# An audio tower layer on one core: x laid out feature first by the host and loaded straight into the convolution's operand

## The chip, the cores and the metric

The kernel runs on one core of one Trainium2 chip. The metric is the device time of one execution in microseconds. The kernel before takes 1429.96 us, the median of three runs (1429.06 to 1432.81).

## What is computed

64 sequences of 125 rows of 256 features go through a strided convolution, an attention block and a feed-forward block that itself holds an attention, a dense gated unit and a mixture of eight experts. What bears on the change is the start:

```
# x: (64, 125, 256); kernel 2, stride 2, one zero row of padding at the end
xb = pad(x).reshape(64, 63, 2, 256)
h  = einsum('btki,oik->bto', xb, conv_w) + conv_b + xb.mean(axis=2)
h  = layernorm(h) * ln_gamma + ln_beta
h  = h + attention(layernorm(h))        # 16 heads, causal
h  = h + ffn(layernorm(h))              # dense path (attention, gated unit) + top-2 of 8 experts
```

## The kernel before

The 64 sequences are cut into 8 groups of 8. A sequence has 63 convolved rows and gets a slot of 64, so that a group is four tiles of 128 rows (512 columns when turned). The kernel has two phases. The first runs the eight groups through convolution, attention, the dense path and the router, and sends every row to a buffer ordered by expert. The second, from about 1100 us, runs the experts over tiles of that buffer and joins the results. The change touches the first phase alone.

The first phase is a software pipeline over groups, written out by hand for each engine (`pipeline`, L227): `half(0, None)`, a loop of seven `half(g + 1, g)`, then `half(None, 7)`. In a loop pass the front part A (convolution, first attention) of group g + 1 is interleaved with the rear part B (second attention, gated unit) of group g. The engines wait for each other through semaphores; each engine's instructions run in the order written, so the order in `half` is the order of the work.

How x enters, before: SP loads a group's x with four transfers (`load_x`, L283) into `x_in`, two taps of 256 features side by side for every output row, 62 rows of each slot by one transfer and the last row by another; GpSimd has cleared the padding at the start (L389, L390). TensorE turns `x_in` in 16 transposes of 128 x 128 into PSUM banks 4 to 7 (`turn_x`, L722, which runs through the helper `turn` at L719); ScalarE copies chunks 0 and 2 and VectorE chunks 1 and 3 into `xT` (L594, L1328), the operand with the features on the partitions. `conv` (L732) multiplies it, tile by tile, with the weights `convw` (through `project`, L713: four chunks a tile, two matmul records each). The mean of the two taps is folded into `convw` once, by VectorE (L1094, `s_fold`). `xT` shares its buffer with `hidT`, the hidden units of the gated unit.

`turn_x` is the first thing that TensorE does in a pass. Before it, at the end of the pass before, stand `queries(1)`, `keys(1)` and `route`; after it `score(1, gb, 0)`, `values(1)` and the convolution of tile 0. In the loop it waits until the keys were copied (`s_k`), the logits read (`s_lgs`) and the scaled rows of an earlier group done (`s_rt`). A score needs the keys of one tile masked per head, `kM`, which GpSimd makes (`mask_keys`, L411, L419) from the copied keys; `before` (L1127) on VectorE then reduces the scores (L1133) and subtracts the maximum (L1135), ScalarE takes the exponent (L526) and copies the values `v` (L557), and TensorE turns the probabilities (L816).

At the start SP queues in this order: the identity, mask, `lower`, `colv`, `rowv`, `own`, the first x (after GpSimd's clearing), `convw`, the attention weights, the router, the three ffn weights and two small tables, then the second x once the first is turned. The four engines wait for all six first tables together (`s_w[0]`, 96). VectorE clears the two buffers `v`, sets their ones, makes the scales and the rounded identity and mask, and folds `convw` last.

## Time and profile before

| what | value |
|---|---|
| median of three runs | 1429.96 us (1429.06 to 1432.81) |
| span of the profiled execution, first to last instruction | 1425.1 us |
| own time of the profiled execution | not listed; the median is 4.9 us over the span |
| busy TensorE, VectorE, ScalarE, GpSimd | 85%, 52%, 32%, 31% of the span |
| mean granted clock of TensorE | 0.928 of full speed |
| loop passes of the first phase | seven, of 130 to 133 us |

The profile is one execution taken on the chip. Busy shares are means over stages with different limits; the chain of work that ended last and the timeline of a stage say what a stage waits for. A matmul's end is modelled.
### The profile page before, as it was taken

What the parts mean: (1) busy time and instruction counts of PE and PEld (TensorE: products, weight loads), DVE (VectorE), ACT (ScalarE), POOL (GpSimd) and SP (SyncE); (2) the same over time, 40 slices, a digit from 0 to 9 for tenths busy, and PEclk for the clock granted to TensorE, in tenths of its full rate; (3) what the DMA queues carried; (4) which work ended last, traced back from release to release, by engine and by line L of the source; (5) the groups of instructions that cost most, each with busy time, mean ns of one, the idle gap of its engine ahead of it and who ended that gap; (6) DMA issues with size and microseconds to landing.
All of it is one profiled execution on the core that took longest, in us unless ns stands there. A gap on an engine that the chain in (4) does not pass through costs nothing.

```text
span 1425.1 us, 22831 instructions
## 1 busy us (share of the span) xinstructions
PE 1215.9 (85%) x7296; PEld 953.1 (67%) x7297; DVE 736.0 (52%) x1782; ACT 449.4 (32%) x947; POOL 443.8 (31%) x428
## 2 busy tenths in 40 slices
PE   0587899989989998999899989989996889999940
PEld 0365777767776777777677767776775767777730
DVE  2343654465346445643653474447345356666647
ACT  0142332333232223323322323233222234444432
POOL 0052150324124231503150324224140733333333
PEclk9798899999998998999899989998997899999975
DMA  5300000100010000000000100000011313333336
GB/s 133 125 2 9 21 31 1 36 8 30 0 43 0 30 19 24 20 10 29 15 30 0 42 1 30 15 0 0 30 59 75 138 56 107 108 110 109 117 135 234
DMA packets 38427, 70.60 MB, mean 50 GB/s; under 512 B 5757, under 2 KB 28160, under 8 KB 36480
## 3 DMA queue, kind: packets, MB, share of 16 engines
q1 hardware_dynamic: 27552, 48.68, 10.8%
q0 software_dynamic: 6672, 17.45, 3.3%
q10 hardware_dynamic: 4176, 4.13, 0.9%
q8 instruction: 15, 0.25, 0.1%
q14 instruction: 12, 0.10, 0.0%
HBM read 43.81 MB, written 27.48 MB: 50 GB/s over the span
## 4 chain that ended last, share of the span: by engine, by line
PE 73%; DVE 10%; ACT 7%; issue 5%; DMA 2%; POOL 1%; SPq 1%; DVEq 0%; ACTq 0%; POOLq 0%
PE ps L713 20%; PE ps L799 8%; PE ps L877 6%; PE ps L868 4%; PE ps L1038 4%; PE ps L816 4%; PE ps L830 4%; PE ps L870 4%; PE ps L869 4%; PE ps L719 3%; PE ps L792 2%; DMA x_in<-in_x 2%; PE ps L1017 2%; PE ps L1015 2%; PE ps L1016 2%
## 5 line engine op out<-in xcount | busy, mean ns | idle before, releaser
L419 POOL TENSOR_TENSOR kM<-kT,colv 128x1024 f32<-128x1024 f32 x64 | 121.7, 1913 | 164.5 <-DVE kT L1154 75.0
L400 POOL TENSOR_TENSOR vare<-mv,epsv 128x4 f32<-128x4 f32 x24 | 4.8, 200 | 474.6 <-DVE mv L1114 474.6
L1133 DVE TENSOR_REDUCE mx<-ps 128x16 f32<-128x1024 f32 x64 | 78.3, 1224 | 114.5 <-PE ps L799 114.5
L1163 DVE SCALAR_TENSOR_TENSOR gate<-gate,ps 128x512 f32<-128x512 f32 x64 | 44.0, 688 | 177.5 <-ACT gate L572 177.5
L533 ACT ACTIVATE pT<-ps 128x512 f32<-128x512 f32 x128 | 76.5, 597 | 187.4 <-PE ps L816 187.4
L713 PE MATMUL ps<-nT,attnw 128*128 128x512 f32 x256 | 119.7, 618 | 8.4 <-ACT nT L538 8.4
L877 PE MATMUL ps<-w,xT 128*128 128x256 f32 x512 | 124.0, 385 | 0.4 <-DVE xT L1167 0.4
L799 PE MATMUL ps<-kM,qE 128*128 128x256 f32 x512 | 123.8, 385 | 0.5 <-POOL kM L419 0.5
L526 ACT ACTIVATE probs<-scores 128x1024 f32<-128x1024 f32 x64 | 67.7, 1057 | 144.9 <-DVE scores L1135 144.9
L868 PE MATMUL ps<-hdT,w 128*128 128x512 f32 x256 | 109.2, 427 | 4.2 <-DVE xT L1167 2.8
L816 PE MATMUL ps<-ident,probs 128*128 128x128 f32 x512 | 80.9, 281 | 33.8 <-ACT probs L526 13.4
L877 PEld LDWEIGHTS ps<-w,xT 128*128 128x128 f32 x512 | 94.2, 189 | 14.4 <-DVE xT L1167 0.8
L799 PEld LDWEIGHTS ps<-kM,qE 128*128 128x128 f32 x512 | 95.1, 195 | 11.5 <-POOL kM L419 0.7
L870 PE MATMUL ps<-hdT,w_low 128*128 128x512 f32 x256 | 101.6, 397 | 0.0
L869 PE MATMUL ps<-hdT_low,w 128*128 128x512 f32 x256 | 101.3, 396 | 0.0
L816 PEld LDWEIGHTS ps<-ident,probs 128*128 128x128 f32 x512 | 59.6, 142 | 59.0 <-ACT probs L526 24.5
L830 PEld LDWEIGHTS ps<-v,pT 128*64 128x64 f32 x2048 | 72.9, 143 | 35.7 <-issue 20.0
L830 PE MATMUL ps<-v,pT 128*64 128x34 f32 x2048 | 86.4, 231 | 11.0 <-DVE o L1146 7.8
L713 PEld LDWEIGHTS ps<-nT,attnw 128*128 128x128 f32 x256 | 49.2, 197 | 64.2 <-issue 53.0
L713 PE MATMUL ps<-attnw,oT 128*128 128x256 f32 x256 | 84.2, 502 | 5.5 <-ACT oT L564 5.5
L1038 PE MATMUL ps<-wd,mhidT 128*128 x288 | 79.4, 398 | 9.5 <-ACT mhidT L662 6.3
L572 ACT ACTIVATE gate<-ps 128x512 f32<-128x512 f32 x64 | 38.1, 596 | 153.1 <-PE ps L870 153.1
(162 smaller groups left out, 2373.7 us busy)
## 6 DMA issues: line engine op xcount, KB each, us to landing
m<-sent SPq DMA_DIRECT2D x72, 130.0 KB, 2.1
zg<-back SPq DMA_DIRECT2D x8, 1024.0 KB, 6.5
x_in<-in_x SPq DMA_DIRECT2D x16, 496.0 KB
wu_whole<-in_ew SPq DMA_DIRECT2D x1, 4096.0 KB, 13.6
my<-y_mid SPq DMA_DIRECT2D x32, 128.0 KB, 2.4
out<-my ACTq DMA_DIRECT2D x16, 252.0 KB
y_mid<-y SPq DMA_DIRECT2D x7, 512.0 KB, 3.0
attnw<-in_attn_w SPq DMA_DIRECT2D x1, 2048.0 KB, 12.9
```

Source lines behind the costliest of these rows:

```text
L419: pool.tensor_tensor(kM[:, j % 2, :, :, :, :].rearrange("p c s r k -> p (c s) r k"), src, own, ALU.mult)\
L533: act.activation(pT[:, c, :], ps[:, 2, :], ACT.Copy).then_inc(s_pT_a, 1)
L713: mm = pe.matmul(dst, left(c), right(c), start=(c == 0), stop=(c == chunks - 1))
L799: mm = pe.matmul(ps[:, bank + s, R * SLOT * c:R * SLOT * (c + 1)], qE[a][:, c, 2 * j + s, :, :], kM[:, j % 2, c, s, :, :], start=False, st ...
L816: mm = pe.transpose(ps[:, 2, P * r:P * r + P], probs[:, R * c + r, :, :], ident[:])
L830: mm = pe.matmul(ps[SLOT * e:SLOT * e + SLOT, 3, at:at + 2 * VW], pT[:, c, P * r + SLOT * e:P * r + SLOT * e + SLOT], v[a][:, j, head(c, r ...
L868: pe.matmul(to, high, hdT[:, k, :], start=(k == 0), stop=False)
L869: pe.matmul(to, high, hdT_low[:, k, :], start=False, stop=False)
L870: mm = pe.matmul(to, low, hdT[:, k, :], start=False, stop=(k == C - 1))
L877: mm = pe.matmul(ps[:, 6 + j // 2, D * (j % 2):D * (j % 2) + D], hidT[:, i % 4, P * j:P * j + P], w2[:, i, :], start=(i == 0 and j % 2 == ...
L1038: mm = pe.matmul(ps[:, 6 + r, 0:D], mhidT[:, r, c, :], wd[:, bass.ds(e, 1), c, :].rearrange("p e i -> p (e i)"), start=(c == 0), stop=(c = ...
L1133: link("ab"[a], g, dve.tensor_reduce(mx[:, j % 2, :], both.rearrange("p s (r k) -> p (s r) k", k=SLOT), AX, ALU.max))
```

## The change

The host lays x out with the features of both taps on 128 partitions in four chunks, padding included. A group's x is one transfer of 128 partitions of 8 KB into `xT`, and the transposes, their copies and `x_in` with its clearing are gone. `hidT` gets a buffer of its own of the same size in place of `x_in`. The waits of `turn_x` move to the first tile of `conv`, SP waits for the last convolution tile of a group (`s_conv`) before it loads the next x, and the order of the start is another: the first x second in the queue and `convw` third, tables split over several semaphores, the clearing of `v` on GpSimd, the fold ahead of VectorE's other setup. The long list of semaphores is left out below.

```diff
@@ -84,7 +84,7 @@
                 return a
 
 
-        x_in = s1("x_in", [P, T, 2 * D])
+        xT = s1("xT", [P, XC, GT])
         convw = s1("convw", [P, XC, D])
         h0 = s1("h0", [P, T, D])
         nT = s1("nT", [P, C, GT])
@@ -123,7 +123,7 @@
         hdT = s1("hdT", [P, C, GT], F32R)
         hdT_low = s1("hdT_low", [P, C, GT], F32R)
         gate = s1("gate", [P, 2, GT])
-        xT = hidT = s1("xT", [P, XC, GT])
+        hidT = s1("hidT", [P, UD // 2, GT])
         y = s1("y", [P, T, D])
         bst = s1("bst", [P, T, 6])
         mv = s1("mv", [P, T, 2])
...
@@ -281,38 +281,32 @@
         @block.sync
         def _(sp):
             def load_x(g):
-                for s in range(2):
-                    src = x[g, :, s]
-                    sp.dma_start(x_in[SLOT * s:SLOT * s + TOK - 1, :, :],
-                                 src[:, 0:L - 1, :].rearrange("j (t k) i -> t j (k i)", k=2)).then_inc(s_x, 16)
-                    sp.dma_start(x_in[SLOT * s + TOK - 1:SLOT * s + TOK, :, 0:D],
-                                 src[:, L - 1:L, :].rearrange("j t i -> t j i")).then_inc(s_x, 16)
+                sp.dma_start(xT[:], x[g]).then_inc(s_x, 16)
 
             def save_b(g):
                 sp.wait_ge(s_y, g + 1)
                 sp.dma_start(y_mid[g].rearrange("j p i -> p j i"), y[:]).then_inc(s_yst, 16)
 
-            sp.dma_start(ident[:], ident_in).then_inc(s_w[0], 16)
-            sp.dma_start(mask[:], mask_in).then_inc(s_w[0], 16)
-            sp.dma_start(lower[:], lower_in).then_inc(s_w[0], 16)
-            sp.dma_start(colv[:], cols).then_inc(s_w[0], 16)
-            sp.dma_start(rowv[:], rows).then_inc(s_w[0], 16)
-            sp.dma_start(own[:], own_in).then_inc(s_w[0], 16)
-            sp.sem_inc(s_yst, PRIME)
-            sp.wait_ge(s_pad, 2)
+            sp.dma_start(ident[:], ident_in).then_inc(s_ident, 16)
             load_x(0)
             sp.dma_start(convw[:], conv_w).then_inc(s_w[1], 16)
+            sp.dma_start(colv[:], cols).then_inc(s_w[0], 16)
+            sp.dma_start(mask[:], mask_in).then_inc(s_w[0], 16)
+            sp.dma_start(rowv[:], rows).then_inc(s_rowv, 16)
             sp.dma_start(attnw[:], attn_w).then_inc(s_w[2], 16)
             sp.dma_start(router[:], router_in).then_inc(s_w[2], 16)
+            sp.dma_start(lower[:], lower_in).then_inc(s_route_in, 16)
+            sp.dma_start(own[:], own_in).then_inc(s_route_in, 16)
+            sp.sem_inc(s_yst, PRIME)
             for i, w in enumerate((w1_in, w3_in)):
                 sp.dma_start(w13_whole[:, i, :, :], w).then_inc(s_w[3], 16)
             sp.dma_start(w2[:], w2_in).then_inc(s_w[3], 16)
             sp.dma_start(before_t[:], before_in).then_inc(s_w[3], 16)
             sp.dma_start(marks[:], marks_in).then_inc(s_w[3], 16)
-            sp.wait_ge(s_xt_ps, XC)
+            sp.wait_ge(s_conv, T)
             load_x(1)
             with sp.Fori(0, G - 2) as g:
-                sp.wait_ge(s_xt_ps, g * XC + 2 * XC)
+                sp.wait_ge(s_conv, g * T + 2 * T)
                 load_x(g + 2)
                 save_b(g)
             save_b(G - 2)
@@ -386,13 +380,14 @@
 
         @block.gpsimd
         def _(pool):
-            pool.memset(x_in[:, 0:2, :], 0.0).then_inc(s_pad, 1)
-            pool.memset(x_in[:, 2:4, :], 0.0).then_inc(s_pad, 1)
+            for a in range(2):
+                pool.memset(v[a][:], 0.0).then_inc(s_vzero, 1)
             pool.memset(nhalf[:], -0.5).then_inc(s_const, 1)
             pool.memset(epsv[:], EPS).then_inc(s_const, 1)
             pool.memset(pfence[:], 0.0).then_inc(s_pfence, 1)
             pool.wait_ge(s_const, 2)
-            pool.wait_ge(s_w[0], 96)
+            pool.wait_ge(s_w[0], 32)
+            pool.wait_ge(s_rowv, 16)
 
             def power(g, k):
 
@@ -518,8 +513,7 @@
 
         @block.scalar
         def _(act):
-            act.wait_ge(s_w[0], 96)
-            act.wait_ge(s_setup, 9)
+            act.wait_ge(s_setup, 5)
 
             def exps(a, g, j):
                 act.wait_ge(s_s_sub, g * 8 + 4 * a + j + 1)
@@ -588,10 +582,6 @@
 
             def half(ga, gb):
                 A, Bh = ga is not None, gb is not None
-                if A:
-                    for c in range(0, XC, 2):
-                        act.wait_ge(s_xt_ps, ga * XC + c + 1)
-                        act.activation(xT[:, c, :], ps[:, 4 + c, :], ACT.Copy).then_inc(s_xt_a, 1)
                 if Bh:
                     exps(1, gb, 0)
                     evac_v(gb)
@@ -704,8 +694,7 @@
 
         @block.tensor
         def _(pe):
-            pe.wait_ge(s_w[0], 96)
-            pe.wait_ge(s_setup, 9)
+            pe.wait_ge(s_ident, 16)
 
             def project(dst, left, right, chunks=C):
 
@@ -719,27 +708,23 @@
                         mm = pe.transpose(ps[:, bank + c, P * j:P * j + P], src[:, j, P * c:P * c + P], ident[:])
                     mm.then_inc(done, 1)
 
-            def turn_x(g):
-                pe.wait_ge(s_x, g * 64 + 64)
-                if not isinstance(g, int):
-                    pe.wait_ge(s_k, g * 4)
-                    pe.wait_ge(s_lgs, g)
-                if not isinstance(g, int):
-
-                    pe.wait_ge(s_rt, PRIME + (g - 1) * 2)
-                turn(x_in, 4, s_xt_ps, XC)
-
             def conv(g, tiles_of):
                 if isinstance(g, int):
                     pe.wait_ge(s_fold, 1)
-                pe.wait_ge(s_xt_a, g * 2 + 2)
-                pe.wait_ge(s_xt_v, g * 2 + 2)
+                elif 0 in tiles_of:
+
+                    pe.wait_ge(s_k, g * 4)
+                    pe.wait_ge(s_lgs, g)
+                    pe.wait_ge(s_rt, PRIME + (g - 1) * 2)
+                pe.wait_ge(s_x, g * 16 + 16)
                 for j in tiles_of:
                     project(ps[:, 4 + j, 0:D], lambda c: xT[:, c, P * j:P * j + P], lambda c: convw[:, c, :], XC)\
                         .then_inc(s_conv, 1)
 
             def turn_n(a, g):
                 pe.wait_ge(s_n, g * (2 * T) + T * (a + 1))
+                if isinstance(g, int) and not a:
+                    pe.wait_ge(s_setup, 5)
                 if a:
                     pe.wait_ge(s_oT_a, g * 4 + 2)
                 turn(n[a], 0, s_nT_ps)
@@ -902,8 +887,6 @@
 
             def half(ga, gb):
                 A, Bh = ga is not None, gb is not None
-                if A:
-                    turn_x(ga)
                 if Bh:
                     score(1, gb, 0)
                     values(1, gb)
@@ -1070,16 +1053,20 @@
         @block.vector
         def _(dve):
             dve.memset(chosen[:], 0.0).then_inc(s_setup, 1)
-            dve.memset(v[0][0:SLOT], 0.0).then_inc(s_setup, 1)
-            dve.memset(v[0][SLOT:P], 0.0).then_inc(s_setup, 1)
-            dve.memset(v[1][0:SLOT], 0.0).then_inc(s_setup, 1)
-            dve.memset(v[1][SLOT:P], 0.0).then_inc(s_setup, 1)
-            dve.wait_ge(s_setup, 5)
+            dve.wait_ge(s_ident, 16)
+            dve.wait_ge(s_w[1], 16)
+
+            for c in range(XC):
+                at = P * (c % 2)
+                fold = dve.scalar_tensor_tensor(out=convw[:, c, at:at + P], in0=ident[:], scalar=0.5,
+                                                in1=convw[:, c, at:at + P], op0=ALU.mult, op1=ALU.add)
+            fold.then_inc(s_fold, 1)
+            dve.wait_ge(s_vzero, 2)
             for a in range(2):
                 for s in range(2):
                     ins = dve.memset(v[a][SLOT * s:SLOT * s + SLOT, :, :, s, HD:VW], 1.0)
             ins.then_inc(s_setup, 1)
-            dve.wait_ge(s_w[0], 96)
+            dve.wait_ge(s_w[0], 32)
             dve.tensor_scalar(qscale[:], colv[:, MEVEN:MEVEN + 2], QSCALE, None, ALU.mult).then_inc(s_const, 1)
             dve.tensor_copy(identr[:], ident[:]).then_inc(s_setup, 1)
             dve.tensor_copy(maskr[:], mask[:].unsqueeze(1).broadcast_to([P, C * R // 2, SLOT])).then_inc(s_setup, 1)
@@ -1087,13 +1074,7 @@
             for c in range(C):
                 ins = dve.tensor_scalar(qbias[:, c, :], qscale[:], colv[:, BQ + c:BQ + c + 1], None, ALU.mult)
             ins.then_inc(s_setup, 1)
-            dve.wait_ge(s_w[1], 16)
-
-            for c in range(XC):
-                at = P * (c % 2)
-                fold = dve.scalar_tensor_tensor(out=convw[:, c, at:at + P], in0=ident[:], scalar=0.5,
-                                                in1=convw[:, c, at:at + P], op0=ALU.mult, op1=ALU.add)
-            fold.then_inc(s_fold, 1)
+            dve.wait_ge(s_rowv, 16)
             dve.sem_inc(s_rt, PRIME)
 
             count = {"a": 0, "b": 0}
@@ -1322,10 +1303,6 @@
             def half(ga, gb):
                 count["a"] = count["b"] = 0
                 A, Bh = ga is not None, gb is not None
-                if A:
-                    for c in range(1, XC, 2):
-                        dve.wait_ge(s_xt_ps, ga * XC + c + 1)
-                        dve.tensor_copy(xT[:, c, :], ps[:, 4 + c, :]).then_inc(s_xt_v, 1)
                 if Bh:
                     before(1, gb, 0)
                 if A:
@@ -1369,6 +1346,7 @@
                     before(0, ga, 0)
                 if A and not Bh:
                     dve.wait_ge(s_w[3], 80)
+                    dve.wait_ge(s_route_in, 32)
                     dve.tensor_copy(filled[:], marks[:, 0:E])
                 if Bh:
                     hidden(gb, 0)
@@ -1515,6 +1493,12 @@
     def per_feature(b):
         return np.asarray(b).reshape(C, P).T
 
+    def taps_first(x):
+
+        padded = np.zeros((B, SLOT, 2, C, P), np.float32)
+        padded.reshape(B, 2 * SLOT, D)[:, :L] = x
+        return padded.reshape(G, GT, XC, P).transpose(0, 3, 2, 1)
+
     rows = np.stack([np.asarray(b) for b in (L0_tok_conv_b, L0_tok_ln_gamma, L0_tok_ln_beta, L0_attn_bv, L0_attn_bo,
                                              L0_ffn_attn_norm_w, L0_ffn_ff_norm_w, L0_ffn_moe_norm_w)])
     even = (np.arange(P) % 32 < HD).astype(np.float32)[:, None]
@@ -1525,7 +1509,7 @@
     own = 2 * np.concatenate([np.arange(P)[:, None] * T + np.arange(T), B * SLOT + np.arange(P)[:, None]], axis=1)
     before = np.stack([np.triu(np.ones((P, P), np.float32), 1), np.ones((P, P), np.float32)], axis=1)
     arrays = {
-        "x": np.asarray(x).reshape(G, T, 2, L, D),
+        "x": taps_first(x),
         "rows": np.ascontiguousarray(np.broadcast_to(rows, (P,) + rows.shape)),
         "cols": np.concatenate([per_feature(L0_attn_bq), per_feature(L0_attn_bk), even, 1 - even, pair], axis=1),
         "ident": np.eye(P, dtype=np.float32),
```

## Rows read from the trace of the kernel before

**Rows 1.** The page: busy us (share) by engine; the chain's shares by engine.

```profile
PE 1215.9 (85%) x7296; PEld 953.1 (67%) x7297; DVE 736.0 (52%) x1782; ACT 449.4 (32%) x947; POOL 443.8 (31%) x428
...
PE 73%; DVE 10%; ACT 7%; issue 5%; DMA 2%; POOL 1%; SPq 1%; DVEq 0%; ACTq 0%; POOLq 0%
```

**Rows 2.** Chain of waits, 0 to 120 us: start us, us, what.

```profile
10.47 27.57 DMA x_in<-in_x
...
38.17 3.66 PE ps L719 x16
...
42.69 7.16 PE ps L713 x32
...
62.26 1.98 PE ps L719 x8
```

**Rows 3.** Stretches: length, TensorE busy (records), granted clock, DMA share, GB/s.

```profile
12.00:16.00 4.00, 0.00 (x0) 1.00 0.13 39
...
36.00:40.00 4.00, 1.83 (x9) 1.00 1.01 400
```

**Rows 4.** Timeline of a loop boundary: start, us, engine, line, operation [idle before].

```profile
260.13 1.85 PE L713 MATMUL ps<-router,nT 128*128 128x8 f32 x16
...
261.20 3.79 POOL L419 TENSOR_TENSOR kM<-kT,colv 128x1024 f32<-128x1024 f32 x2 [0.68 <-DVE kT L1158]
...
262.67 1.96 PE L719 MATMUL ps<-ident,x_in 128*128 128x128 f32 x16 [0.69 <-DVE lg L1228]
...
264.94 1.89 PE L799 MATMUL ps<-kM,qE 128*128 128x256 f32 x8
...
266.87 1.23 DVE L1133 TENSOR_REDUCE mx<-ps 128x16 f32<-128x1024 f32 x1 [1.51 <-PE ps L799]
...
273.08 0.63 PE L816 MATMUL ps<-ident,probs 128*128 128x128 f32 x4 [1.07 <-ACT v L557]
...
290.66 1.99 PE L713 MATMUL ps<-convw,xT 128*128 128x256 f32 x8
```

**Rows 5.** Timeline of the start, 0 to 60 us.

```profile
0.71 0.95 POOL L389 MEMSET x_in<- 128x1024 f32 x1 [0.29 <-POOLq L1549]
...
1.16 0.42 SPq L296 DMA_DIRECT2D mask<-in_mask  x1
...
38.98 0.90 DVE L1094 SCALAR_TENSOR_TENSOR convw<-ident,convw 128x128 f32<-128x128 f32 x4 [27.00 <-DMA convw<-in_conv_w]
39.37 1.28 ACT L594 ACT_TABLE_LOAD   x1 [39.37 <-PE ps L719]
```

**Rows 6.** The page, DMA issues: count, KB each, us from issue to landing.

```profile
rowv<-in_rows SPq DMA_DIRECT2D x1, 1024.0 KB, 4.7
...
y_mid<-y SPq DMA_DIRECT2D x7, 512.0 KB, 3.0
```

**Rows 7.** Timeline of the first group, 60 to 131.5 us.

```profile
63.41 0.60 ACT L538 ACTIVATE nT<-ps 128x512 f32<-128x512 f32 x1 [21.66 <-PE ps L719]
64.26 0.60 ACT L538 ACTIVATE nT<-ps 128x512 f32<-128x512 f32 x1 [0.26 <-PE ps L719]
...
72.25 3.70 ACT L611 ACTIVATE w<-w_whole 128x2048 fp32r<-128x2048 f32 x2
```

**Rows 8.** Timeline of TensorE at the third and the last boundary.

```profile
390.35 1.85 PE L713 MATMUL ps<-router,nT 128*128 128x8 f32 x16
392.88 2.88 PE L719 MATMUL ps<-ident,x_in 128*128 128x128 f32 x16 [0.69 <-DVE lg L1228]
...
924.99 2.51 PE L719 MATMUL ps<-ident,x_in 128*128 128x128 f32 x16 [0.69 <-DVE lg L1228]
```

**Rows 9.** Stretches at the third boundary, columns as in rows 3.

```profile
393.88:394.88 1.00, 1.00 (x6) 0.50 0.00 0
...
396.88:397.88 1.00, 1.00 (x6) 0.85 0.14 18
```

**Rows 10.** Chain of waits at the third boundary, 236 to 400 us.

```profile
398.72 1.24 DVE mx L1133
```

More of the change, by code:

```diff
@@ L193, in program @@
         s_w = [sem(f"s_w{i}") for i in range(4)]
-        names = ("x pad const setup fold xt_ps xt_a xt_v conv order_a order_b var vare rstd n hbo nT_ps nT_a "
+        names = ("x vzero const setup fold ident rowv route_in conv order_a order_b var vare rstd n hbo nT_ps nT_a "
                  "q_ps k_ps q k km v_ps v0 v1 s_ps s_sub p pT_ps pT_a pv o oT_ps oT_a wo ss msq rms rt "
@@ L200, in program @@
         sems = {name: sem("s_" + name) for name in names}
-        (s_x, s_pad, s_const, s_setup, s_fold, s_xt_ps, s_xt_a, s_xt_v, s_conv, s_order_a, s_order_b, s_var, s_vare,
+        (s_x, s_vzero, s_const, s_setup, s_fold, s_ident, s_rowv, s_route_in, s_conv, s_order_a, s_order_b, s_var, s_vare,
          s_rstd, s_n, s_hbo, s_nT_ps, s_nT_a, s_q_ps, s_k_ps, s_q, s_k, s_km, s_v_ps, s_v0, s_v1, s_s_ps,
```

## The prediction

> **What bounds the kernel now.** I read the page first. TensorE is busy for 85% of the span and holds 73% of the chain that ended last [rows 1], so most work taken off TensorE should show, provided that nothing else ends just as late at that place. The transposes of x stand there once per group, eight times in all, so the question is what ends last around each of them, and the chain of waits and the timeline answer that.
>
> The first one is special. The chain of the first 65 us [rows 2] is not TensorE work: 27.57 us of it is the wait for the first x, up to 38.17 us; only then come the 16 transposes (3.66 us), a copy, the 32 records of the convolution (42.69 to 49.85) and, after the layer norms, the transposes of n at 62.26. The table of stretches says why x was so late [rows 3]: from 12 to 16 us the DMA engines were 0.13 busy at 39 GB/s with nothing else under way, while at 36 to 40 us they moved 400 GB/s. The load's shape is slow, not the memory.
>
> The other seven stand at the boundary of two loop passes. In the timeline of one [rows 4] the router's matmuls run from 260.13 to 261.98; the transposes of x begin at 262.67, the scores at 264.94, and the first reduction of the scores (DVE mx) at 266.87. All the while GpSimd makes the masked keys that these scores need: two in 3.79 us from 261.20, the first therefore ready at about 261.20 + 1.91 = 263.11. The transposes thus cover a wait that lies under them.
>
> **The change part by part: the start.** SP's first transfer is the identity. x takes the second place, which the mask has today, issued at 1.16 us [rows 5]. Its new shape, 128 partitions of 8 KB, is that of the row vectors, 1024 KB landing 4.7 us after issue [rows 6]: 5.9 us. The convolution's weights are next, 512 KB. The step from 512 KB (3.0 us) to 1024 KB (4.7 us) [rows 6] makes 1.7 us for them: 7.6 us. VectorE now folds the identity into them before its other setup: 0.90 us [rows 5], with two handovers 8.7 us. The convolution is 7.16 us at the clock that it had [rows 2].
>
> It will hardly have that clock. The first 16 transposes took 3.66 us [rows 2], those of a warm boundary 1.96 [rows 4]; the former ran at about half speed, and the convolution behind them, 4.5 us after the first of them, at full speed. Without them the convolution is itself the first work: I take half speed for its first 4 us, 2 us more (bounds: none, and all of it at half, 7.2 us). It ends at 8.7 + 7.2 + 2.0 = 17.9 instead of 49.85: 32.0 us gained.
>
> The granted clock in the stretches reads 1.00 at 36 to 40 us, when those slow transposes ran [rows 3], and by that column alone the convolution would start at full speed and the sum would be 2 us lower. The Trainium skill (TensorE: Matmul & The Clock Gate, What's actually happening) states the opposite, that the throttled clock is the default and activity releases it; the durations of the transposes agree with that statement and not with the column.
>
> One cost comes back. ScalarE's load of its function table (1.28 us) waits today behind the first transposes of x [rows 5], where half of it is hidden. Its first instruction is now the copy of nT. The two copies stand at 63.41 and 64.26 [rows 7]; with the table load between the wait and the first, they end at 63.4 + 1.28 + 1.2 = 65.9 instead of 64.86: 1.0 us lost. The start gains 31.0. Its bounds: the convolution's weights 2 us later and all of the convolution at half speed, 24; no clock loss and no table cost, 34.
>
> **What is late next in the start.** The whole queue of first loads is some 7.8 MB; at 3.4 us a MB [rows 6] it has landed by about 30 us. ScalarE needs the last of it, the ffn weights, for its split at 72.25 [rows 7], which becomes 41; the attention weights (4.6 MB from the front, about 17 us) are needed at 34; the row vectors (about 11 us) by the bias add of the convolution's first tile, and the tile that sets the end comes at 17.9. The clearing of v goes to GpSimd: 2176 columns by the row of 1024 in 0.95 us [rows 5] are 2.0 us each, 4.1 us in all, over before VectorE's fold; uncovered it would cost 4. VectorE's wait for the convolution's weights has the setup of the queries' scale and of the mask behind it, about 2 us of work that nobody needs before ScalarE's first copy at about 32 us.
>
> **The boundary.** After the route matmuls TensorE goes straight to the mask matmuls and then waits for the masked keys. The scores begin at about 263.2 instead of 264.94, and the reduction at 265.13 instead of 266.87: 1.75 us. VectorE's two copies and ScalarE's two go too; neither is late. What is next after the reduction is ScalarE, whose copies of v release TensorE at 273.08 [rows 4]; they hang on the same scores, and the values matmuls that they also read begin when the scores end. So the 1.75 is passed on. The waits that stood before the transposes (keys copied, logits read) now stand before the convolution, 6 us later than the boundary, long met. Nothing of GpSimd's order changes; its queue now sets 263.1, the new late one. Seven boundaries: 12.3 us. Bounds for one: 0 if GpSimd or a handover is later than I read, and 1.96 + 0.69 of the gap before it, all that TensorE spends there.
>
> SP's wait moves from the transposes to the last convolution tile (290.66 [rows 4], 28 us into a pass). Behind it in SP's queue stands the store of y, which waits for the end of the pass anyway. The x of the next pass is read more than 100 us later; a load of 4.7 us is hidden there, and would cost up to 4.7 us a pass without that cover.
>
> **The clock at the boundaries.** Same instructions, two outcomes: at two of the seven (131 and 262 us) the transposes took 1.96 us, at five they took 2.88 down to 2.51 [rows 8], with the granted clock at 0.50, the lower level of 1.2 GHz, from about 393.9 to 396.9 us in the third [rows 9]. From the route matmuls to the reduction it is 398.72 - 390.35 = 8.37 us there [rows 8, 10] and 6.74 in the warm case [rows 4]: 1.6 us each. After the change the thin stretch (route, mask matmuls, a wait of 0.5 us) is about as thin as the route and its gap today, so I expect the fall neither always nor never, and take the middle, 3.5 of 7 in place of 5: 1.5 x 1.6 = 2.4 us gained. Ends: none left (8 gained), all seven (3.2 lost).
>
> **The sum.** The span is 1425.1 and the median of the runs 1429.96, 4.9 us around it that stay. 31.0 + 12.3 + 2.4 = 45.7; 1429.96 - 45.7 = 1384.3, so 1384.
>
> **The rivals.** First, the start gains and the boundary does not: the wait for the masked keys and the reduction takes the whole place of the transposes. 1430 - 31 - 2 = 1397. For it, GpSimd is busy up to the boundary; against it, the 263.11 above. Chance 0.10.
> Second, x is not alone in front: the transfers behind it share the engines, or x lands on few engines again as at 12 to 16 us [rows 3]. At 39 GB/s 1 MB takes 27 us, the convolution ends near 40 and the start gains 10: 1430 - 10 - 12 - 2 = 1406. This is also the case where the change does not do what it says. Against it, the row vectors of the same shape. Chance 0.06.
> Third, the clock gives more: no boundary falls, and other thin stretches fall shorter. 8 instead of 2.4, and some 3 more: 1375. Chance 0.14.
> Fourth, slower: TensorE, without the 16 transposes as filler, loses its clock at every boundary and gets it back only after the scores, values and convolution. Today the loss is 1.6 us; it would have to exceed (31 + 12.3)/7 = 6.2 more at each of the seven to eat the gain. With 7 us more at each, that is some 14 us of TensorE's work there at half speed, the time would be 1430 - 43 + 49 = 1436. Against it, today's loss is over 3 us after it began [rows 9], and the dense work after the scores' start is the same as before. Chance 0.02. The Trainium skill (TensorE: Matmul & The Clock Gate, HAM oscillation) describes such a kernel, in which bursts with waits between them start at the lower clock each time. The boundaries here show both the fall and the quick return.
>
> **How the numbers follow.** The forecast, 1384, has 0.68 with its own span of 1378 to 1391; the rivals have 0.10, 0.06, 0.14 and 0.02. The low end is the sum of the upper bounds, 34 + 12.3 + 8 = 54, 1376, and 2 for other thin stretches: 1374. The high end is the start's lower bound with all boundaries fallen: 24 + 12.3 - 3.2 = 33, 1397. That takes in the first and third rivals and leaves out the others. Within 0.3% (4.3 us, about what a measurement can tell from no change) lies next to nothing: 0.97 faster, 0.01 same, 0.02 slower.
>
> **What would show it.** In the profile after: the first convolution matmuls near 9 us and about 9 us long, the first transposes of n near 31, and no x wait in the chain beyond 6 us; at each boundary, scores that begin right behind a GpSimd masked key, with TensorE's idle time there put down to it; passes of 128 to 131 us in place of 130 to 133; the table load before the first copy of nT. Scores that begin where they did, or a convolution that waits for x near 27 us, would prove me wrong.

## The result

The changed kernel takes 1379.61 us (four runs, 1378.56 to 1380.06) against 1429.87 us of the kernel before (1429.06 to 1432.81): a ratio of 0.9653 with a 95% interval of 0.9633 to 0.9673, 50 us less. The forecast was 1384, in a range of 1374 to 1397.

The page after: busy time and share by engine, the chain by engine and the load of x. The engine shares have hardly moved from [rows 1], since span and work went together; 26.5 us of TensorE's busy time are gone, and the chain's share of DMA has gone from 2% to below 0.5%.

```profile
span 1378.2 us, 22447 instructions
...
PE 1189.4 (86%) x7168; PEld 925.4 (67%) x7169; DVE 716.8 (52%) x1762; ACT 440.0 (32%) x931; POOL 445.4 (32%) x428
...
PE 70%; DVE 12%; ACT 7%; issue 7%; POOL 4%; DMA 0%; DVEq 0%; POOLq 0%; ACTq 0%; SPq 0%
...
xT<-in_x SPq DMA_DIRECT2D x8, 1024.0 KB, 4.9
```

The chain of waits after, 0 to 95 us (start, us, what), answers to [rows 2]. In place of 27.57 us for x there are 5.89 for the convolution's weights; the convolution runs from 8.63 to 18.78, not from 42.69 to 49.85; the table load now stands between the transposes of n and the copies of nT.

```profile
1.63 5.89 DMA convw<-in_conv_w
7.63 0.91 DVE convw L1061 x4
8.63 10.15 PE ps L702 x32
...
31.18 1.13 PE ps L708 x4
32.38 1.28 ACT L532
33.67 1.09 ACT nT L532 x2
34.81 12.45 PE ps L702 x32
```

A loop boundary after, in the timeline (start, us, engine, line, operation, in brackets the idle time before and what ended it), answers to [rows 4]. TensorE waits 0.60 us, and what ends it is GpSimd's masked key. From the start of the router's matmuls to the reduction it is 621.27 - 616.22 = 5.05 us; it was 6.74.

```profile
616.22 1.85 PE L702 MATMUL ps<-router,nT 128*128 128x8 f32 x16
617.28 3.78 POOL L414 TENSOR_TENSOR kM<-kT,colv 128x1024 f32<-128x1024 f32 x2 [0.67 <-DVE kT L1139]
...
619.24 1.99 PE L784 MATMUL ps<-kM,qE 128*128 128x256 f32 x8 [0.60 <-POOL kM L414]
...
621.27 1.23 DVE L1114 TENSOR_REDUCE mx<-ps 128x16 f32<-128x1024 f32 x1 [2.75 <-PE ps L784]
```

Only one of the seven boundaries lost the clock, that is, did part of its work at about half speed. In this one, the second, the granted clock was 0.51, near the lower level of 1.2 GHz, in the first 2 us of its scores. They take 3.67 us in place of 1.99, and the router-to-reduction time is 6.74 us. The last line is the stretch of 229.70 to 231.70 (columns as in [rows 3]: length, TensorE busy, granted clock, DMA share, GB/s).

```profile
226.69 1.85 PE L702 MATMUL ps<-router,nT 128*128 128x8 f32 x16
...
229.72 3.67 PE L784 MATMUL ps<-kM,qE 128*128 128x256 f32 x8 [0.61 <-POOL kM L414]
233.43 1.22 DVE L1114 TENSOR_REDUCE mx<-ps 128x16 f32<-128x1024 f32 x1 [4.44 <-PE ps L784]
...
229.70:231.70 2.00, 1.98 (x5) 0.51 0.03 9
```

The router's matmuls mark the passes, and these marks say where the time went. The first stood at 128.70 us and stands at 98.16: the start gave 30.5. From the first to the eighth it was 926.8 us and is 908.5: the seven passes gave 18.3. From the eighth to the end it was 369.6 and is 371.6, 2 us more. That makes 46.9 in the two profiled executions; the medians differ by 50.3. The experiment on the kernel before bears on the rest.

The boundary is not the only place of a pass where the clock falls. Some 40 us into a pass, around the output projection of the attention (`attnw`, `oT`) and the queries behind it, the granted clock is 0.50 for some microseconds in both kernels. Here are the fourth pass after, from 487.79, and the fifth, from 616.22, each with a stretch of its granted clock:

```profile
526.28 5.59 PE L702 MATMUL ps<-attnw,oT 128*128 128x256 f32 x16 [0.69 <-ACT oT L558]
533.90 3.70 PE L702 MATMUL ps<-nT,attnw 128*128 128x512 f32 x8 [0.74 <-ACT nT L532]
...
525.50:529.50 4.00, 3.31 (x9) 0.50 0.00 0
...
653.89 3.72 PE L702 MATMUL ps<-attnw,oT 128*128 128x256 f32 x16 [0.74 <-ACT oT L558]
660.51 1.97 PE L708 MATMUL ps<-ident,n 128*128 128x128 f32 x8 [2.90 <-DVE n L1102]
663.16 5.41 PE L702 MATMUL ps<-nT,attnw 128*128 128x512 f32 x8 [0.69 <-ACT nT L532]
...
660.00:664.00 4.00, 2.81 (x9) 0.50 0.00 0
```

In the fourth the slow stretch lies on the projection, in the fifth, later, on the transposes of n and the matmuls behind them, and that costs 2.5 us more. A pass less its router-to-reduction time is 124.7 us in six of the seven passes before and 123.5 in one; after, it is about 123.4 in four and 125.9 in three. So this loss moved too, but the seven still add up to 871.4 us in either kernel, and the 18.3 us can be read at the boundaries. I had not foreseen that equality; it is luck.

### The profile page after: what moved, and what is told of

Its sections match the earlier page's. It is cut to its first block, busy times and chain, and to the rows that moved or that the text cites. A ratio compares the mean times of both kernels' runs of the same rounds, so it can differ in the third digit from the quotient of the medians.

```text
span 1378.2 us, 22447 instructions
## 1 busy us (share of the span) xinstructions
PE 1189.4 (86%) x7168; PEld 925.4 (67%) x7169; DVE 716.8 (52%) x1762; ACT 440.0 (32%) x931; POOL 445.4 (32%) x428
## 3 DMA queue, kind: packets, MB, share of 16 engines
q1 hardware_dynamic: 24576, 48.88, 10.5%
## 4 chain that ended last, share of the span: by engine, by line
PE 70%; DVE 12%; ACT 7%; issue 7%; POOL 4%; DMA 0%; DVEq 0%; POOLq 0%; ACTq 0%; SPq 0%
PE ps L702 18%; PE ps L784 8%; PE ps L862 6%; PE ps L853 4%; PE ps L801 4%; PE ps L815 4%; PE ps L855 4%; PE ps L854 4%; PE ps L1021 4%; PE ps L777 2%; PE ps L998 2%; PE ps L1000 2%; PE ps L999 2%; PE ps L708 2%; DVE scores L1116 2%
## 5 line engine op out<-in xcount | busy, mean ns | idle before, releaser
L702 PE MATMUL ps<-nT,attnw 128*128 128x512 f32 x256 | 124.1, 636 | 7.4 <-ACT nT L532 7.4
L784 PE MATMUL ps<-kM,qE 128*128 128x256 f32 x512 | 123.4, 384 | 4.7 <-POOL kM L414 4.7
L862 PE MATMUL ps<-w,hidT 128*128 128x256 f32 x512 | 123.9, 385 | 0.4 <-DVE hidT L1148 0.4
L862 PEld LDWEIGHTS ps<-w,hidT 128*128 128x128 f32 x512 | 94.2, 189 | 14.3 <-DVE hidT L1148 0.8
L495 POOL DMA_INDIRECT back<-z,target x72 | 71.6, 994 | 39.0 <-ACT z L646 19.6
```

The source lines that it names most:

```text
L702: mm = pe.matmul(dst, left(c), right(c), start=(c == 0), stop=(c == chunks - 1))
L784: mm = pe.matmul(ps[:, bank + s, R * SLOT * c:R * SLOT * (c + 1)], qE[a][:, c, 2 * j + s, :, :], kM[:, j % 2, c, s, :, :], start=False, st ...
L862: mm = pe.matmul(ps[:, 6 + j // 2, D * (j % 2):D * (j % 2) + D], hidT[:, i % 4, P * j:P * j + P], w2[:, i, :], start=(i == 0 and j % 2 == ...
```

## The experiments

### The shape of the load alone

```diff
-                for s in range(2):
-                    src = x[g, :, s]
-                    sp.dma_start(x_in[SLOT * s:SLOT * s + TOK - 1, :, :],
-                                 src[:, 0:L - 1, :].rearrange("j (t k) i -> t j (k i)", k=2)).then_inc(s_x, 16)
-                    sp.dma_start(x_in[SLOT * s + TOK - 1:SLOT * s + TOK, :, 0:D],
-                                 src[:, L - 1:L, :].rearrange("j t i -> t j i")).then_inc(s_x, 16)
+                sp.dma_start(x_in[:], x[g]).then_inc(s_x, 16)
```

The host's padding and the transposes' wait for one transfer in place of four are left out here.

> The kernel before with one thing changed: the host pads x into the slots, so that a group's x is one transfer of 128 partitions of 8 KB into x_in; queue order, transposes and copies stay as they were. My theory (the start's gain is the shape of the load, not the transposes): x lands near 9 us, the 16 transposes begin near 12 us once VectorE's setup is done, the convolution ends near 24 in place of 49.85 us, the passes stay at 130 to 133 us; about 26 us gained, 1404 us. Rival (the load was late because of its place in the queue or the clearing before it): x still lands near 38 us and the time stays at 1430 us.

Measured: 1405.94 us, ratio 0.9815 (0.9796 to 0.9835). In the chain of waits of its first 75 us nothing waits for x any more: VectorE's clearing and setup release the transposes, which were at 38.17.

```profile
12.08 3.66 PE ps L714 x16
15.76 0.70 DVE xT L1323
16.60 9.56 PE ps L708 x32
```

The convolution ends at 26.2, the first router matmuls come at 104.6 us: 24 of the start's 30.5 us are the shape of the load. The rival falls, since queue order and clearing stayed. The convolution took 2.4 us more than the 7.16 of the kernel before. Why is open: it begins 4.5 us behind the start of the transposes, as it did there (42.69 - 38.17), and there it ran at full speed. Five of seven boundaries take 8.4 us, as before, but not the same five: the second and the fourth to the seventh, where the kernel before has the third to the seventh.

The Trainium skill (DMA: Bandwidth & Descriptors, Why a DMA increments its semaphore by 16 and not by 1) gives a reason for the slow shape: a transfer issued from SP runs on the largest number of engines, 16 at most, that divides both sides' outer dimension, which by that rule is 2 for 62 partitions and 16 for 128. The traces agree: a share of 0.13 is 2 of 16 engines [rows 3], and 1024 KB over 128 partitions land in 4.9 us. The edit also makes one transfer of four and 8 KB runs of 2 KB ones, which no run separates from the 128 partitions; but 39 GB/s on 2 engines are 19.5 for each and 400 on 16 are 25, so most of the factor is the number of engines.

### The whole new start, with the transposes kept

```diff
+                if A:
+                    turn_x(ga)
                 if Bh:
                     score(1, gb, 0)
```

`turn_x` is that of before, from `x_in`, with the four copies into `xT`; they and the load into `x_in` are left out here.

> The changed kernel with the transposes kept: the whole new order of the start and a load of 128 partitions of 8 KB, but rows first into x_in, then the 16 transposes and four copies of before in every group. My theory: the start gains as much as in the changed kernel (transposes from about 6 us under the half-speed clock, convolution at full speed behind them and the fold, its end near 18 us, table load hidden again), and the boundaries stay as before (route to first reduction 6.7 us or 8.4 us): 1429.9 - 31 = 1399 us, so that the loop owes about 19 us to the transposes. Rival (the transposes on TensorE are what the start gains too): the convolution ends some 4 us later, near 22, and the time is 1403 us or more.

Measured: 1401.27 us, ratio 0.9793 (0.9774 to 0.9813). The timeline of its start:

```profile
6.54 3.64 PE L712 MATMUL ps<-ident,x_in 128*128 128x128 f32 x16 [6.54 <-DMA x_in<-in_x]
...
10.51 1.29 DVE L1321 COPY xT<-ps 128x512 f32<-128x512 f32 x2 [0.19 <-DMA rowv<-in_rows]
...
11.94 7.14 PE L706 MATMUL ps<-convw,xT 128*128 128x256 f32 x32 [1.76 <-DVE xT L1321]
```

The convolution ends at 19.1, against 18.8 in the changed kernel, and the first router matmuls come at 97.67, 0.5 us ahead of the changed kernel. At the start the transposes therefore cost nothing: they run while the weights are folded, they take the slow stretch upon themselves (7.14 us behind them against 10.15 us without), and they hide the table load. The convolution would have been earlier still but for the copies into `xT`, which on both engines begin only behind VectorE's setup, at 10.4 us on ScalarE and 10.5 on VectorE; VectorE's wait for the row vectors is 0.19 us of that. In the passes all is as before: boundaries of 6.75 and 8.4 us, five of them slow, 926.7 us for the seven. So the change as named, no transposes, is worth 1401.3 - 1379.6 = 21.7 us between the medians. The profiled executions show 18.2 of it in the passes, -0.5 at the start and 1.3 in the second phase, which the change does not touch. The load's shape and the new order of the start brought the other 29.

### Sixteen transposes put back at the boundaries

```diff
+            def fill(g):
+                pe.wait_ge(s_k, g * 4)
+                pe.wait_ge(s_lgs, g)
+                pe.wait_ge(s_rt, PRIME + (g - 1) * 2)
+                for i in range(16):
+                    pe.transpose(ps[:, 4 + i // 4, P * (i % 4):P * (i % 4) + P], ident[:], ident[:])
...
+                if A and Bh:
+                    fill(ga)
                 if Bh:
                     score(1, gb, 0)
```

> The changed kernel with 16 transposes of the identity put back at the seven boundaries, behind the same waits as before (keys copied, logits read, scaled rows done); nothing reads their results. My theory (at a boundary the transposes cost 1.75 us of TensorE's time over the wait for the masked keys, their copies nothing): route to first reduction is again 6.7 us at full clock and 8.4 us where the clock falls, about 12 us more than the changed kernel for the places and up to 7 more for the clock: 1392 to 1399 us. Rival (the gain at a boundary is that of the copies on VectorE and ScalarE): the time stays within 3 us of the changed kernel, 1380 to 1383.

Measured: 1400.24 us, ratio 0.9778 (0.9758 to 0.9797), 20.6 us over the changed kernel. The seven passes take 926.8 us, those of the kernel before to the tenth, with no copy on VectorE or ScalarE. One of the five boundaries that lost the clock, from the timeline:

```profile
626.75 1.85 PE L702 MATMUL ps<-router,nT 128*128 128x8 f32 x16
...
629.29 2.77 PE L716 MATMUL ps<-ident 128*128 128x128 f32 x16 [0.69 <-DVE lg L1218]
...
632.71 2.37 PE L791 MATMUL ps<-kM,qE 128*128 128x256 f32 x8
...
635.12 1.23 DVE L1123 TENSOR_REDUCE mx<-ps 128x16 f32<-128x1024 f32 x1 [6.07 <-PE ps L791]
```

The loop's gain is TensorE's transposes alone; the copies were free. The rival falls. The other 2.3 us between the medians are not of the boundaries: the profiled executions have 0.9 at the start and 1.7 in the second phase.

### Four transposes in the wait

```diff
+            def fill(g):
+                pe.wait_ge(s_k, g * 4)
+                pe.wait_ge(s_rt, PRIME + (g - 1) * 2)
+                for i in range(4):
+                    pe.transpose(ps[:, 5, P * (i % 4):P * (i % 4) + P], ident[:], ident[:])
...
+                if A and Bh:
+                    fill(ga)
                 if Bh:
                     score(1, gb, 0)
```

> The changed kernel with 4 transposes of the identity at the seven boundaries, before the mask matmuls and without the wait for the logits: about 0.5 us of TensorE's work where it waits 0.6 us for the masked key. Theory A (the wait for GpSimd's masked key sets the start of the scores): the scores begin where they did, 1.19 us before kM of the second key ends less than 0.2 us later, and the time is 1379.6 within 2 us, apart from where the clock falls. Theory B (TensorE itself ends last there): 0.45 us at each of seven, 1382.8 us. On the clock: if the thin stretch at the boundary decides, it falls at one of seven boundaries or at none, as in the changed kernel.

Measured: 1381.53 us (1379.32 to 1381.68), ratio 0.9645 (0.9626 to 0.9664). The fifth boundary in the timeline:

```profile
617.58 1.85 PE L702 MATMUL ps<-router,nT 128*128 128x8 f32 x16
...
619.28 0.63 PE L715 MATMUL ps<-ident 128*128 128x128 f32 x4
...
620.60 1.99 PE L790 MATMUL ps<-kM,qE 128*128 128x256 f32 x8 [0.22 <-POOL kM L414]
```

The scores begin 620.60 - 617.58 = 3.02 us behind the route's start, as without the four, and the wait has shrunk from 0.60 to 0.22 us: theory A at all seven. One boundary lost the clock, as in the changed kernel. The 1.9 us between the medians is not from the boundaries, since the seven passes take 908.8 us against 908.5; in the profiled executions 1.2 lie ahead of the first router matmuls, and the intervals overlap.

### Sixteen transposes in a dense stretch

```diff
                 if Bh:
                     down(gb, 7)
+                if A and Bh:
+                    for i in range(16):
+                        pe.transpose(ps[:, 2 + i // 4 % 2, P * (i % 4):P * (i % 4) + P], ident[:], ident[:])
                 if A:
                     queries(1, ga)
```

> The changed kernel with 16 transposes of the identity in each loop pass, but in a dense stretch, before the second attention's queries, where TensorE has no wait; the boundary itself stays as in the changed kernel. They make a pass 1.75 us longer. Theory S (the boundary's own instructions decide: with the transposes and the gap before them the clock falls there at five of seven, without them at one): route to first reduction stays at 5.06 us at six boundaries and 6.7 at one. Theory P (it is the moment at which the thin stretch comes, and so the length of the passes, that decides): the number of boundaries at the lower clock changes, to three or more. The time by S is 1379.6 + 12.3 = 1392, by P up to 1398 us.

Measured: 1392.93 us, ratio 0.9747 (0.9727 to 0.9768). Three boundaries now lose the clock, one wholly (6.75 us) and two in part (6.04), though their instructions are those of the changed kernel. One of the partial ones in the timeline:

```profile
488.53 1.85 PE L702 MATMUL ps<-router,nT 128*128 128x8 f32 x16
...
491.55 2.99 PE L784 MATMUL ps<-kM,qE 128*128 128x256 f32 x8 [0.60 <-POOL kM L414]
494.57 1.23 DVE L1117 TENSOR_REDUCE mx<-ps 128x16 f32<-128x1024 f32 x1 [3.74 <-PE ps L784]
```

The number meets theory P's bound of three, and theory S in its strict form falls: with the same instructions a boundary can keep the clock, lose it or lose it in part. That the added work is what raised the number is less sure. This is one execution, and of the six others without 16 transposes at the boundary one had two (the experiment on the table), three had one and two had none. The time is close to what S would give, since the clock's part is small.

### A warm array for the first convolution

```diff
             pe.wait_ge(s_ident, 16)
+            for i in range(24):
+                pe.transpose(ps[:, i // 4 % 2, P * (i % 4):P * (i % 4) + P], ident[:], ident[:])
```

> The changed kernel with 24 transposes of the identity on TensorE at the very start, from the identity's landing near 2.6 us until the convolution's weights are folded; nothing reads them. My theory (the first convolution is 3 us longer than in the kernel before because it is TensorE's first work and runs its first part at half clock): the convolution takes 7.2 us in place of 10.15 and ends near 15.9, the first transposes of n come at 28.2 in place of 31.18 us, 1376.6 us. Rival (its first tile waits for data or for the fold, not for the clock): the convolution stays at 10.1 us, 1379.6 us.

Measured: 1375.78 us, ratio 0.9619 (0.9599 to 0.9639). The chain of waits of its first 60 us:

```profile
8.64 7.19 PE ps L704 x32
...
28.23 1.13 PE ps L710 x4
```

The convolution is 2.96 us shorter with the same start, and the first transposes of n come 2.95 us earlier, the first router matmuls 2.8. Data and fold came as before, so the rival falls: work on TensorE ahead of the convolution is what it lacked. That the array ran at about half speed is read from durations, as the granted clock's column says 1.00 there. The 3.0 us are also the largest such loss of six executions with this start: the convolution took 10.15 us in the changed kernel, and between 8.98 and 10.04 in the five others with no TensorE work ahead of it. The shortest is that of the kernel with four transposes in the wait:

```profile
9.02 8.98 PE L702 MATMUL ps<-convw,xT 128*128 128x256 f32 x32 [9.02 <-DVE convw L1069]
```

### The table loaded early

```diff
+            act.wait_ge(s_ident, 16)
+            act.activation(mjunk0[:], ident[:, 0:T], ACT.Copy)
             act.wait_ge(s_setup, 5)
```

> The changed kernel with one small ScalarE copy of the identity's first four columns before ScalarE's first wait, so that the table is loaded near 3 us. My theory (the table load lies between the first transposes of n and the first copy of nT): the first queries begin 1.1 us earlier, 33.7 in place of 34.81 us, 1378.5 us. Rival (it is covered by TensorE's second half of the transposes): no change.

Measured: 1377.19 us, ratio 0.9627 (0.9607 to 0.9647). In the chain the wait has gone:

```profile
31.44 1.98 PE ps L711 x8
33.44 0.61 ACT nT L535
34.09 12.87 PE ps L705 x32
```

From the first transposes of n to the queries it is 2.65 us in place of 3.63: the load cost 0.98. It now stands at the very front, ahead even of the identity's landing:

```profile
0.71 1.28 ACT L518 ACT_TABLE_LOAD   x1 [0.71 <-PEq L1536]
```

In this execution the convolution's weights landed 0.35 us later, so the queries came 0.72 earlier; and two boundaries lost the clock. The medians differ by 2.4 us, more than the edit explains and within what one kernel's runs differ by: the median of the kernel before itself, measured anew beside each group of experiments, went from 1427.9 to 1431.5 us.

### The masked key in two halves

```diff
+                if j == 0 and a == 1:
+                    past(pool, s_s_ps, g * 8 + k - 1)
+                    mine = colv[:, PAIR:PAIR + R].unsqueeze(1).unsqueeze(3).broadcast_to([P, 2, R, SLOT])
+                    for c in range(C):
+                        pool.wait_ge(s_k, g * 4 + 2 * a + 1 + c)
+                        part = kT[a][:, j, c, :].rearrange("p (s k) -> p s k", s=2).unsqueeze(2).broadcast_to([P, 2, R, SLOT])
+                        ins = pool.tensor_tensor(kM[:, 0, c, :, :, :], part, mine, ALU.mult)
+                    ins.then_inc(s_km, 1)
+                    return
```

> The changed kernel with GpSimd's first masked key of part B made in two halves, each behind its own copy of the keys, so that half of it is done while VectorE copies the other half. My theory (the masked key is what the scores at the boundary wait for): the scores begin about 0.5 us earlier after the route matmuls, 2.5 in place of 3.03 us, then limited by the mask matmuls; 3.5 us over seven boundaries, 1376.1 us. Rival (TensorE's own work ends as late): no change.

Measured: 1373.26 us, ratio 0.9603 (0.9583 to 0.9623). The same boundary in its timeline:

```profile
612.15 1.85 PE L711 MATMUL ps<-router,nT 128*128 128x8 f32 x16
612.50 2.06 POOL L415 TENSOR_TENSOR kM<-kT,colv 128x512 f32<-128x512 f32 x2
613.86 0.72 PE L786 MATMUL ps<-maskr,identr 128*128 128x256 f32 x4
...
614.61 1.99 PE L793 MATMUL ps<-kM,qE 128*128 128x256 f32 x8
```

GpSimd begins 0.35 us after the route matmuls in place of 1.06, the scores at 2.46 in place of 3.02, without idle time before them. Six boundaries gain 0.57 us each and the first 0.87, 4.3 together; no boundary lost the clock in this execution, which is 1.7 more. Together 6.0; the seven passes are 5.7 us shorter in the trace (902.8), and the medians differ by 6.3. The masked key was the late one.

### All three

The edits of the last three experiments together.

> The changed kernel with all three: the idle transposes at the start, the early table load and the masked key in two halves. If the three places are independent, their gains add: 3.0 + 1.1 + 3.5 us, 1372 us. If the clock's falls move with the pass length, as the passes of 128.4 and 131.0 us suggest, the sum can miss by 2 or 3 us either way.

Measured: 1369.55 us (1368.71 to 1371.63), ratio 0.9577 (0.9557 to 0.9597), the fastest kernel here, 10.1 us under the changed one. Its convolution takes 7.19 us from 8.52, its first queries come at 30.76 in place of 34.81, its boundaries take 4.49 us (the first 4.19) and none lost the clock.

```profile
8.52 7.19 PE ps L716 x32
...
30.76 13.23 PE ps L716 x32
```

At their places the single gains are all there: 4.05 us at the first queries, 4.3 at the boundaries, 1.7 of clock. Not all of that arrives. At the first router matmuls 2.7 of the 4.05 are left (95.48 against 98.16), the passes are 5.6 shorter and the second phase 0.9, 9.2 us of span in all. Nor do the gains of the three medians add: 3.8, 2.4 and 6.3 would be 12.6.

### The kernel before, a second time

> The kernel before, unchanged, for a second profiled execution. The first one has a span of 1425.1 us, the runs have spans of 1424.4 to 1432 and the median's would be 1428. Theory (executions of one kernel differ in where the clock falls, in the passes and in the second phase, by some 3 us): a span of 1426 to 1431, the start to the first router matmuls at 128.7 us again, five or more of seven boundaries at 8.4 us, and the difference in the second phase, 371 to 374 us from the last router matmuls to the end in place of 369.6. Rival (the first profiled execution is typical and 4.9 us lie around the span): a span near 1425 and a time 4.9 us over it.

Measured: a span of 1428.4 us and a time of 1430.34. The last router matmuls of this execution, and of the first one:

```profile
1055.31 1.85 PE L713 MATMUL ps<-router,nT 128*128 128x8 f32 x16
```

```profile
1055.48 1.85 PE L713 MATMUL ps<-router,nT 128*128 128x8 f32 x16
```

The whole first phase agrees within 0.2 us, with five slow boundaries, the same ones. All of the 3.3 us lies in the second phase, 373.1 us against 369.6, which the change does not touch. Across the profiled executions of all kernels here that phase goes from 369.6 to 373.8 us. What lies around a span is 1.9 to 2.0 us in each of 25 runs of the kernel before, whose spans go from 1424.4 to 1432.8. The first profiled execution was a quick one, and the rival falls.

## Why the prediction was right

**The load.** x and the convolution's weights were expected at 7.6 us and the convolution at 8.7; they came at 7.5 and 8.63. The price taken from the row vectors [rows 6], 4.7 us, held for the new shape, 4.9, and the experiment with the shape alone confirms it as the main cause.

**The clock at the start.** The convolution was 3.0 us over its 7.16 us, where I had 2.0; the column of the granted clock would have had none. The experiment with the warm array shows that work ahead of it removes the loss: 7.19 us with the same data and the same start. The 2.0 was inside what the executions show, 1.8 to 3.0 (8.98 to 10.15 us).

**The table load.** 1.0 us foreseen, 0.98 measured. The start as a whole: 31.0 foreseen; 64.91 - 34.81 = 30.1 at the first queries and 30.5 at the first router matmuls.

**What was named as cover held.** The second transfer of x was issued at 18.8 us, ScalarE's split of the ffn weights began at 41.75 without a wait, and x is not in the chain of any later pass.

**The boundary.** 1.75 us foreseen, 6.74 - 5.06 = 1.68 measured, and the wait for the masked key in the transposes' place, 0.60 us, where I had put it. Seven times 1.68 is 11.8 of the 12.3.

**The clock at the boundaries: the mis-sized term.** I argued that the thin stretch stays about as thin and took 3.5 falls in place of 5. There was one, a gain of 5 x 1.63 - 1.68 = 6.5 us where the sum had 2.4. These two terms, 11.8 and 6.5, make the 18.3 of the passes, because the clock's loss elsewhere in the passes came to the same sum in both kernels. The sum had put any change there at nothing without a reason, and it came out at nothing by luck. What was mis-sized is the middle between neither and always: it was nearer to neither. All five profiled executions with 16 transposes at the boundary (the kernel before twice, the two with transposes kept and the one with them put back) had five falls, the seven without them had none to three. What sets the number stays open. Not the boundary's instructions alone, since the same ones keep and lose the clock; whether work elsewhere in the pass shifts it is suggested by one execution.

**The sum.** 31.0 + 12.3 + 2.4 = 45.7 was foreseen and 30.5 + 11.8 + 6.5 = 48.8 came. The 50.3 of the medians holds some 1.5 more. The second phase could hold it, 373.1 us in the second execution of the kernel before and 371.6 after, but that is not shown: these are single executions, and that phase varies by 4 us. I also took the 4.9 us between the first profile and the median for what lies around a span; it is 1.9, and the other 3.0 were the quickness of that execution. This did no harm, since the gains were taken off the median.

**The rivals.** A boundary that gives nothing, a slow x and a clock lost at every boundary did not come. The third rival, more from the clock, came in part: 6.5 of its 8 at the boundaries, and none of its 3 elsewhere. The gain is 4.6 us over the sum (50.3 against 45.7): 4.1 of this term, less 1.0 at the start and the boundaries, and the 1.5 that stay open.

## What to carry to other kernels

Before crediting a removed operation, ask what ends just under it: here the transposes hid a wait for masked keys, and of the 2.65 us that they and the gap before them held at each boundary 1.68 were gained, while the larger gain was a load whose shape used 2 of 16 DMA engines. The first work on TensorE was slow in every kernel here; where TensorE has idle time before its data land, a few unread transposes there gave 3 us. Take a second profiled execution before reading the difference of two spans: a stage that the change doesn't touch differed by 3.5 us. And count the clock's loss over the whole pass, since it can move from one place to another.

## What the hardware showed that I had not expected

The granted clock's column says 1.00 from the start of a trace, yet the first work of TensorE ran at about half speed in each kernel: 16 transposes in 3.66 us against 1.96, the convolution in 10.15 against 7.16. And in a loop the clock falls at the same places of the pass again and again, but not in every pass: five of seven boundaries in both executions of the kernel before, the same five, and five again, partly others, in the three other kernels with 16 transposes there; one in the changed kernel. In the kernel before the fall also drifts: over its five slow boundaries the transposes take 2.88 us down to 2.51 and the scores 2.27 up to 2.63, while the router-to-reduction time stays at 8.37.
